# The logit product of the first layer's mean stage with the ReLU tile as the stationary operand

## The diff under test

The four ReLU tiles are loaded as weights, 128 nodes at a time, and `attz` (8 columns) is what moves, so that the logits come out with nodes on partitions. The constant `v_lin` is added by one more matmul per 128 nodes, against an 8 x 8 identity, from a tile that ScalarE fills once per lane. The ScalarE pass over the logits and the four transposes are gone, and the chain is two steps shorter. The float32 logit work of one group on TensorE goes from 4 matmuls (8 records) and 4 transposes (4 records) to 20 matmuls (40 records).

```diff
-    MEAN_STEPS = {"h": 16, "x3": 15}
+    MEAN_STEPS = {"h": 14, "x3": 15}
 ...
         yield W.n(r, n + 4)
         for l in W.lanes(r):
             e.wait_ge(*W.at(r, l, n + 4))
-            for a in range(2):
-                for c in range(2):
-                    i = e.matmul(W.bank[l][0][0:2 * HEADS, :], wts["attz"][:, a, c, :], W.b(f"z{2 * a + c}", l),
-                                 start=a + c == 0, stop=a + c == 2)
-            i.then_inc(W.chain[l].handle, 1)
-        yield W.n(r, n + 6)
-        for l in W.lanes(r):
-            e.wait_ge(*W.at(r, l, n + 6))
             for q in range(4):
-                i = e.transpose(W.bank[l][1][:, q * 2 * HEADS:(q + 1) * 2 * HEADS],
-                                W.buf["lin"][l][0:2 * HEADS, q * P:(q + 1) * P], ident[0:2 * HEADS, 0:2 * HEADS])
+                nodes = slice(q * P, (q + 1) * P)
+                logits = W.bank[l][1][:, q * 2 * HEADS:(q + 1) * 2 * HEADS]
+                e.matmul(logits, W.buf["lin"][l][0:2 * HEADS, 0:P], ident[0:2 * HEADS, 0:2 * HEADS], start=True, stop=False)
+                for a in range(2):
+                    for c in range(2):
+                        i = e.matmul(logits, W.buf[f"z{2 * a + c}"][l][:, nodes], wts["attz"][:, a, c, :], start=False,
+                                     stop=a + c == 2)
             i.then_inc(W.chain[l].handle, 1)
 ...
     def own_scalar(e, W, r, n):
 ...
                 e.wait_ge(*W.at(r, l, n + 2 * a + 1))
+                if r == 0 and a == 0:
+                    e.activation(W.buf["lin"][l][0:2 * HEADS, 0:P], ones[0:2 * HEADS, :], ACT.Identity,
+                                 bias=wts["v_lin"][0:2 * HEADS, 0:1], scale=0.0)
 ...
+
+    def own_vector(e, W, r, n):
         yield W.n(r, n + 5)
         for l in W.lanes(r):
             e.wait_ge(*W.at(r, l, n + 5))
-            e.activation(W.buf["lin"][l][0:2 * HEADS, :], W.bank[l][0][0:2 * HEADS, :], ACT.Identity,
-                         bias=wts["v_lin"][0:2 * HEADS, 0:1]).then_inc(W.chain[l].handle, 1)
-
-    def own_vector(e, W, r, n):
-        yield W.n(r, n + 7)
-        for l in W.lanes(r):
-            e.wait_ge(*W.at(r, l, n + 7))
             e.tensor_copy(W.keep_own(r, l), W.bank[l][1][:, 0:K8 * HEADS].rearrange("p (k h) -> p k h", h=HEADS)
                           ).then_inc(W.chain[l].handle, 1)
```

## The computation

```python
agg = segment_sum(x[src], dst) / maximum(cnt, 1)
h = agg @ W_sl + b_sl + x @ W_sr
xl = (h @ Wg_l + bg_l).reshape(n, heads, d)        # 4 heads of 64
xr = (h @ Wg_r + bg_r).reshape(n, heads, d)
z = leaky_relu(xl[s2] + xr[d2], 0.2)               # s2, d2: the edges and every node's own loop
logit = einsum('ehd,hd->eh', z, att)
```

## Where the time went without the edit

| | |
|---|---|
| time, median of 3 | 9724.56 us (9721.9 to 9736.44) |
| profiled execution, own time | 9722.62 us |
| profiled execution, span | 9720.9 us |
| granted TensorE clock, mean | 0.795 of full |
| busy, share of the span: TensorE matmul | 61% |
| VectorE | 55% |
| ScalarE | 35% |
| GpSimd | 67% |
| first layer's mean stage: first gather to last logit matmul | 6099.3 to about 6720 us |

### Profiler output for the unedited kernel

One profiled execution on the slowest core, in us unless ns is written; L12 is line 12 of the kernel. 1 busy time (PEld: TensorE's weight loads), 2 busy tenths in 40 slices (PEclk: granted clock), 3 DMA queues, 4 the chain that ended last, 5 costly groups with the idle time before them and its releaser, 6 DMA issues. The chain is left out here.

```text
span 9720.9 us, 80861 instructions
## 1 busy us (share of the span) xinstructions
PE 5934.9 (61%) x19923; PEld 3132.1 (32%) x19923; DVE 5320.9 (55%) x15880; ACT 3426.9 (35%) x6461; POOL 6478.6 (67%) x6270
## 2 busy tenths in 40 slices
PE   6556666666669956565655300798877976600487
PEld 6523333333335422222222100343324544300254
DVE  4235555555556556565655588444448865510676
ACT  0034444444423334343434211343435653300244
POOL 6667777777777577777777777774760017767466
PEclk7578888787889977777777555899999998855799
DMA  5853322222259723233323222222334532222353
GB/s 138 110 146 115 104 97 92 93 93 92 94 158 263 233 87 97 89 98 93 92 92 94 77 80 78 67 72 51 78 62 154 168 115 73 72 49 52 99 154 118
DMA packets 1070601, 1018.06 MB, mean 105 GB/s; under 512 B 637888, under 2 KB 693582, under 8 KB 1057586
## 3 DMA queue, kind: packets, MB, share of 16 engines
q1 hardware_dynamic: 797502, 880.42, 28.4%
q0 software_dynamic: 200352, 130.16, 7.7%
q10 hardware_dynamic: 72275, 2.32, 1.0%
HBM read 492.47 MB, written 597.21 MB: 112 GB/s over the span
## 5 line engine op out<-in xcount | busy, mean ns | idle before, releaser
L749 POOL DMA_INDIRECT gathered<-u,place_of_source x1564 | 1642.1, 1050 | 529.7 <-issue 475.6
L749 POOL DMA_INDIRECT gathered<-hop,place_of_source x1564 | 1627.5, 1041 | 525.2 <-issue 475.3
L803 DVE SCALAR_TENSOR_TENSOR first_node_sum<-sums,ends_first,first_node_sum 128x64 f32<-128x64 f32 x4290 | 1190.1, 277 | 9.0 <-DVE sums L793 7.6
L779 DVE TENSOR_TENSOR weighted<-gathered,bank 128x512 f32<-128x512 f32 (+1 forms) x490 | 335.4, 684 | 1549.5 <-DMA gathered<-hop,place_of_source 704.8
L749 POOL DMA_INDIRECT gathered<-x,row_of_source x782 | 810.8, 1037 | 297.4 <-issue 233.7
L793 DVE SCALAR_TENSOR_TENSOR sums<-sums,same_as_before,weighted 128x64 f32<-128x64 f32 x3510 | 972.1, 277 | 63.3 <-DVE weighted L779 39.9
L518 PE MATMUL bank<-dense_a,center 128*128 128x512 f32 x588 | 446.8, 852 | 476.6 <-DVE dense_a L542 273.9
L518 PE MATMUL bank<-dense_tmp,mean 128*128 128x512 f32 x980 | 562.0, 696 | 35.2 <-ACT dense_tmp L527 34.6
L2506 POOL DMA_INDIRECT out_dram<-lane_out,node_to_write x392 | 386.9, 987 | 271.2 <-ACT lane_out L2425 165.2
L749 POOL DMA_INDIRECT pair<-h_sage,row_of_source x391 | 404.3, 1034 | 222.5 <-issue 118.2
L749 POOL DMA_INDIRECT gathered<-y,place_of_source x391 | 406.5, 1040 | 192.7 <-issue 118.8
(11 more groups left out here) (510 smaller groups left out, 14851.1 us busy)
## 6 DMA issues: line engine op xcount, KB each, us to landing
head_sums<-head_sums SPq DMA_DIRECT2D x98, 1024.0 KB, 4.7
y<-conv_out SPq DMA_DIRECT2D x294, 256.0 KB, 3.0
conv_out<-y SPq DMA_DIRECT2D x245, 256.0 KB, 3.3
hop<-sums SPq DMA_DIRECT2D x196, 256.0 KB
turned<-rows_turned SPq DMA_DIRECT2D x196, 256.0 KB, 2.7
cat<-turned SPq DMA_DIRECT2D x196, 256.0 KB
u<-conv_out SPq DMA_DIRECT2D x196, 256.0 KB
lane_raw<-x SPq DMA_DIRECT2D x196, 256.0 KB
```

The lines of the kernel that those rows point to most:

```text
L749: return e.indirect_dma_start(out=into, out_offset=None, in_=tab, in_offset=bass.IndirectOffsetOnAxis(ap=index, axis=0), bounds_check=top, ...
L779: e.tensor_tensor(weighted[g % 2][:, 0:n, :], st.rows_of(g), over(st.weight[:, cols], D), ALU.mult).then_inc(st.weighed.handle, 1)
L803: e.scalar_tensor_tensor(h, row_, flast[:, t:t + 1], h, ALU.mult, ALU.add).then_inc(st.headed.handle, 1)
```

## Measured

New time over old: 1.0321, so slower.

The time rose from 9725.34 us (median of 8 runs, 9721.9 to 9739.7) to 10039.51 us (median of 8, 10032.06 to 10052.59). The ratio is 1.0321, 95% interval 1.031 to 1.0332: 314 us, 3.2% slower. The mean granted clock of the execution went from 0.795 to 0.775.

A forecast was written before the change was run, and what follows sets the result against it. The prediction took TensorE to bound the first layer's mean stage; 74 us for clock falls plus 12 us for the added pairs raised the time by about 86 us to 9810 us, range 9700 to 9930 us.

The forecast's parts named there:

- TensorE is the limit of this stage, so its gains and losses count 49 times: First layer's mean stage: TensorE busy all 120 us of a window at clock 1.00, so changes per group count 49 times.
- 3.87 us are removed per group: Mean stage, per group: the logit product, 3.53 us, and the turn of the logits, 0.34 us, go away.
- A pair of weight load and matmul costs 0.100 to 0.107 us at full clock: Mean stage: 40 added pairs cost 4.0 to 4.3 us per group, 5 to 20 us more in all after the removal.
- The clock falls after many of the narrow pieces, nearly once per group: Mean stage: 4 us of unbroken narrow work per group lowers TensorE's clock, nearly one fall per group, 74 us in all.
- One fall costs 1.7 us, as four microseconds at 0.57 showed in another stage: Price of one clock fall on TensorE: 4 x 0.43 = 1.7 us; entered as 1.5 us x 49 = 74 us.
- The way to the other side: Mean stage: clock stays 1.00, 40 pairs take 3.4 us, 23 us gained, 9702 us; faster by over 0.2% had chance 0.12.
- the 12 us for the pairs: Mean stage: extra time of the added weight-load and matmul pairs at full clock, within an estimate of 5 to 20 us.

## Review

### Why the prediction was right in direction and wrong in size

The main cause of the 314 us: the 40 narrow records of a group (weights of 128 columns, 8 columns moving) pull TensorE's granted clock from 2.4 to 1.2 GHz, once per group of 1,024 rows, and it stays there for about 10 us, most of it under the wide matmuls (512 columns moving) that follow. The stage's clock went from 1.00 to 0.70. When the same weight loads were kept and the small operand was repeated, so that 128 columns moved in place of 8, the clock was 1.00 again and the kernel took 9832.76 us in place of 10039.51.

The bill of the stage, which grew by 309 us: 65 us are the price of the new records at full clock (5.20 us a group for 3.87, in 49 groups), and the other 244 us are the clock. From the low stretch of one group nearly the same comes out: 10.2 us at half rate lose 5.1 us, 250 us in 49 groups.

Step by step:

- *TensorE is the limit of this stage, so its gains and losses count 49 times.* Right. TensorE's record is full from 6146 us until the last groups run out, before and after, and a group went from 11.76 to 17.84 us, 6.08 us, which times 49 is 298 of the 309 us. The ScalarE pass and the two steps of the chain that went away brought nothing to be seen: with 128 columns moving, the stage grew by 103 us and the price of the matmuls alone is 104.
- *3.87 us are removed per group.* Borne out: with the clock held, it gives the 104 us above.
- *A pair of weight load and matmul costs 0.100 to 0.107 us at full clock, from a stage where it takes 0.215 us at half clock.* Wrong: it took 0.130 us on average, 0.124 with 128-row weights and 0.155 with 8-row weights. Two steps failed here. Halving the time for twice the clock didn't hold for these pairs: with 128-row weights the kernel after shows 1.80 / 8 = 0.225 us at 1.2 GHz and 0.99 / 8 = 0.124 us at 2.4 GHz, a factor of 1.8. And 8-row weights were not cheaper. The term was put at 5 to 20 us and was 65, which by itself would have left the time inside the range.
- *The clock falls after many of the narrow pieces, nearly once per group.* Right: it falls once in each group that was read, and the windows of the whole stage show 0.67 to 0.74. In the group shown it falls while the narrow work is still running.
- *One fall costs 1.7 us, as four microseconds at 0.57 showed in another stage.* Wrong, and this is the step that made the range miss. Here a fall starts while narrow work is running, and the clock came back only after about 10 us: 5 us a group and not 1.5, 244 us and not 74. The row was a brief fall after 2 us of idle time, in a later stage with wide work on both sides. The trace of the kernel before has a longer one as well, at the end of the very stage that the change touches. Below are the idle time in front of the brief fall (in brackets), and the windows of the long one, TensorE's busy time second (1.02 of 2 us just before the clock fell):

```profile
7066.69 1.09 PE L1987 MATMUL bank<-ident,pair 128*128 128x128 f32 x8 [1.95 <-DMA pair<-h_sage,row_of_source]
...
6704.00:6706.00 2.00, 1.02 (x6) 0.32 (x4) 0.19 (x1) 1.26 (x2) 0.00 (x0) 1.00 0.00 0
6706.00:6708.00 2.00, 1.96 (x3) 0.93 (x4) 0.00 (x0) 0.00 (x0) 0.00 (x0) 0.56 0.00 0
...
6712.00:6716.00 4.00, 4.00 (x6) 0.55 (x4) 0.00 (x0) 0.00 (x0) 0.00 (x0) 0.50 0.00 0
6716.00:6720.00 4.00, 1.72 (x7) 0.46 (x5) 0.36 (x2) 0.68 (x1) 0.00 (x0) 0.93 0.00 1
```

The long one lasts from about 6706.2 to 6716.5 us, some 10 us, and a fall priced by it costs 5 us. With 49 of them and the 12 us for the pairs the forecast would have been near 9990 us. It too has idle time in front, so neither fall shows what narrow work does, but the two together show that the length of a fall was not known.
- *The way to the other side: the clock holds at 1.00 and pairs cost 0.085 us, 9702 us.* Neither happened. Even with the clock held, as with 128 columns moving, the kernel is 1% slower than before.

The Trainium skill, page "TensorE: Matmul & The Clock Gate", section "LDWEIGHTS (loading the stationary operand)", says that the time of a weight load goes by its columns and not by its rows, so that few rows bring nothing. The trace agrees: in the kernel after, the median weight load was 184 ns with 8 rows and 192 ns with 128, both of 128 columns; the 8-column loads of the old logit product took 90 ns.

The Trainium skill, page "Perfetto Trace Analysis", section "Identifying the Most-Contended Engine", says that the busy share of matmuls is no good measure of how close TensorE is to its limit, and that the rate of arithmetic and the busy share of weight loads are to be used instead. The trace agrees: the matmul row has 120 of 120 us before and after, while the weight loads went from 49.69 to 78.24 us. The fall of the clock doesn't show in that share: with 128 columns moving the loads were at 78.15 us too, at a clock of 1.00 in place of 0.70.

What stays open: why narrow matmuls pull the clock down at all, as the runs show only that the columns moved decide it and the weight loads alone don't; why the low stretches differ in length (with half of the narrow work left out it was 6.8 us, all under other work; in the changed kernel 10.2 us, 7.0 of them under other work); why, with that half left out, four groups in a row had no fall while most others had one; why narrow work in four pieces holds the clock down longer than in one (a clock of 0.56 to 0.63 in place of 0.67 to 0.74); and how many columns between 32 and 128 keep it up. No run left a single piece of ten records in each group.

### What to carry to other kernels

Exchanging stationary and moving operand is not free because the output comes out in the right layout: for its price at full clock count the pairs of weight load and matmul, not the columns (16 times the columns cost 10 to 15%). Here the small operand as the moving one turned 12 records into 40 and cost 65 us by that, and it cost 244 us more by pulling the clock down, most of that under the wide matmuls beside it. Read the granted clock of the stage beside the busy share, in windows of a microsecond or a few, and price a fall by rows in which the same kind of work, and not idle time, stands before it; where there are none, let the range reach as far as the longest fall in the trace. Spreading the narrow work of a group in four pieces among the wide was the worst form here (1055.5 us for the stage against 929.9 in one piece), and adding wide work to dilute it lost time too (978.6 us), though the clock rose from 0.70 to 0.78.

### What the runs showed of the hardware that was not expected

- More work made the kernel faster: moving 128 columns in place of 8 in 20 matmuls of each group brought the clock from 0.70 to 1.00 and the stage from 929.9 to 723.3 us, 207 us back; moving 32 brought nothing (0.70, in a single run).
- The fall need not hit the work that causes it: with half of the narrow work left out, the rest of it in the group shown ran at 2.4 GHz, and the 6.8 us behind it, wide matmuls, at 1.2 GHz. Four groups in a row of the same run had no fall and took 10.39 us each in place of 13.7.
- A pair that moves 8 columns took 0.124 us at full clock, one that moves 128 took 0.136 us (1.09 / 8), with the same weights: 16 times the columns for 10% of time. Ten records with their 8-row weights went from 1.30 to 1.50 us.
- Narrow pairs gained less than twofold from the full clock, 0.225 to 0.124 us, where four records that move 512 columns went from 3.78 to 1.98 us.
